# Routing the second round's 64 tiles as four groups of 16 instead of one of 32 and two of 16

### What does this kernel compute?

```python
def _L0_ffn_ref(x, norm_weight, gate_w, w1, b1, w2, b2):
    t = x * rsqrt(mean(x * x, -1) + 1e-6) * norm_weight
    gate_logits = tokens @ gate_w.T                 # 8 experts
    gate_scores, expert_idx = top_k(gate_logits, 2)
    routing_weights = softmax(gate_scores)
    # every token: the two picked experts' w2(gelu(w1 t + b1)) + b2, weighted and summed
    return x + out

x = x + a_ref(layernorm(x), ...)      # gated scan
x = x + _L0_ffn_ref(layernorm(x), ...)
x = x + b_ref(layernorm(x), ...)      # 16 heads, elu + 1 features, causal sums, divided
x = x + _L0_ffn_ref(layernorm(x), ...)
```

### What does the change do?

The second round's tiles are split into four groups of 16 (24 steps each) with a table of its own for each, so the second round has 96 expert steps instead of 88. The routing of the first three groups is spread over steps 18 to 31 of layer B (before: two routings, steps 21 to 26 and 29 to 31 and after). The last four quads' logits are computed in expert steps 0 to 3 instead of 0 to 8, and the last group is routed in steps 4 to 12 instead of 9 to 17. The order on GpSimd is four scatters, then four gathers. The steps after which `combine` runs are new.

```diff
-    for rnd, t0, tiles, bank in ((0, 0, HT, 0), (0, HT, HT, 1), (1, 0, HT, 0), (1, HT, PT, 1), (1, HT + PT, PT, 2)):
+    for rnd, t0, tiles, bank in ((0, 0, HT, 0), (0, HT, HT, 1), (1, 0, PT, 0), (1, PT, PT, 1), (1, 2 * PT, PT, 2), (1, 3 * PT, PT, 3)):
...
-    BANKS = 3
+    BANKS = 4
...
-    ROUTE_2, ROUTE_3 = 21, 29
+    COUNT_STEP = {2: 20, 3: 23, 4: 30}
...
             scatter(4)
+            scatter(5)
             wait_stored(2)
-            for q in (3, 4):
+            for q in (4, 5):
                 pool.wait_ge(scattered[q], 16 * 2 * GROUPS[q].tiles)
             gather(2, 0, GROUPS[2].tiles)
...
+            wait_stored(5)
+            gather(5, 0, GROUPS[5].tiles)
...
-                    if n == ROUTE_2 + 1:
-                        count(2, 1)
-                    if n == ROUTE_3 + 1:
-                        count(3, 1)
+                    for q in (2, 3, 4):
+                        if n == COUNT_STEP[q]:
+                            count(q, 1)
...
-                        if m == 0:
-                            copy_logits(12, 7, 3 * P)
-                        if m == 2:
-                            copy_logits(13, 7, 3 * P)
-                        if m == 6:
-                            copy_logits(14, 7, 3 * P)
                         if m == 8:
-                            copy_logits(15, 7, 3 * P)
-                            dve.wait_ge(f_logits_copied, QUADS)
+                            route_bases(5)
...
+                        if m < 4:
+                            copy_logits(12 + m, 7, 3 * P)
+                        if m == 3:
+                            dve.wait_ge(f_logits_copied, QUADS)
+                        if m == 4:
+                            route_first(5)
+                        if m == 5:
+                            route_second(5)
+                        if m == 7:
+                            route_counts(5, 7)
...
-                elif q == 3:
-                    combine_after = {13: 0, 15: 1, 22: 2}
...
                 else:
-                    combine_after = {1: 3, 9: 4, 11: 5, 19: 6, 21: 7}
+                    combine_after = {3: {17: (2, 0), 19: (2, 1)},
+                                     4: {3: (2, 2), 5: (2, 3), 13: (3, 0), 15: (3, 1)},
+                                     5: {1: (3, 2), 3: (3, 3), 11: (4, 0), 13: (4, 1)}}[q]
...
-            for c in range(GROUPS[3].tiles // QUAD):
-                combine(3, c)
-            for c in range(GROUPS[4].tiles // QUAD):
+            for c in range(2, PART_CHUNKS):
                 combine(4, c)
+            for c in range(PART_CHUNKS):
+                combine(5, c)
```

More of the change, by code:

```diff
@@ L333, in logits_of @@
         def logits_of(q):
-            buf = tile_inc_all[:, :] if GROUPS[q].rnd == 0 else xnT[:, 1, :]
-            tiles = GROUPS[q].tiles
-            return buf[:, 0:tiles * E].rearrange("p (t e) -> p t e", e=E)
+            g = GROUPS[q]
+            buf, t0 = (tile_inc_all[:, :], 0) if g.rnd == 0 else (xnT[:, 1, :], g.t0)
+            return buf[:, t0 * E:(t0 + g.tiles) * E].rearrange("p (t e) -> p t e", e=E)
         def ranks_psum(q, bank):
@@ L348, in row_of @@
                 return t_rows[:, GROUPS[q].t0 + i, :]
-            if q == 2:
-                return t_rows[:, i, :]
-            return got[:, q - 3, i, :]
+            if q < 4:
+                return t_rows[:, GROUPS[q].t0 + i, :]
+            return got[:, q - 4, i, :]
         def group_of(t):
@@ L753, in experts @@
                     pe.wait_ge(f_turned_copied, 13)
-                    pe.wait_ge(r_counts_copied, 4)
+                    pe.wait_ge(r_counts_copied, 5)
                 turn(0, 0)
@@ L763, in experts @@
                             turn_quad(13, 6)
+                        if m == 1:
+                            logit_quad(13, 7, 3 * P)
+                            turn_quad(14, 6)
                         if m == 2:
-                            logit_quad(13, 7, 3 * P)
-                        if m == 4:
-                            turn_quad(14, 6)
-                        if m == 6:
                             logit_quad(14, 7, 3 * P)
                             turn_quad(15, 6)
-                        if m == 8:
+                        if m == 3:
                             logit_quad(15, 7, 3 * P)
-                        if m == 11:
-                            count(4, 7)
+                        if m == 6:
+                            count(5, 7)
                 else:
@@ L795, in project @@
                     wait(pe, f_turned_copied, quads_through(m - 2))
-                    if m == ROUTE_2 + 3:
-                        pe.wait_ge(r_counts_copied, 3)
+                    for q in (2, 3):
+                        if m == COUNT_STEP[q] + 2:
+                            pe.wait_ge(r_counts_copied, q + 1)
                     for k in range(2):
@@ L1045, in norm_quad @@
                         act.wait_ge(scattered[0], 16 * 2 * GROUPS[0].tiles)
-                    if i == 0 and q == 3:
+                    if i == 0 and q == 4:
                         act.wait_ge(combined, HALVES * CHUNKS)
@@ L1091, in experts @@
                             copy_quad(13, 6)
+                            norm_quad(14)
                         if m == 1:
-                            norm_quad(14)
-                        if m == 3:
+                            copy_quad(14, 6)
                             norm_quad(15)
-                        if m == 4:
-                            copy_quad(14, 6)
-                        if m == 6:
+                        if m == 2:
                             copy_quad(15, 6)
@@ L1101, in experts @@
                             residual(m - 8)
-                        if m == 12:
-                            exponential(4)
+                        if m == 7:
+                            exponential(5)
                 else:
@@ L1196, in step @@
                         norm_quad(quad_at(n + 1))
[L1197 to L1200, removed]
+                    for q in (2, 3, 4):
+                        if n == COUNT_STEP[q]:
+                            exponential(q)
                 act.wait_ge(scaled_b, 1)
@@ L1592, in experts @@
+                        if m == 4:
+                            route_first(5)
+                        if m == 5:
+                            route_second(5)
+                        if m == 7:
+                            route_counts(5, 7)
                         if m == 8:
-                            copy_logits(15, 7, 3 * P)
-                            dve.wait_ge(f_logits_copied, QUADS)
+                            route_bases(5)
                         if m == 9:
-                            route_first(4)
+                            route_ranks(5)
@@ L1597, in experts @@
                         if m == 10:
-                            route_second(4)
+                            slots_of(5, 0)
                         if m == 11:
[L1600 to L1608, removed]
@@ L1609, in experts @@
-                        if m == 17:
-                            route_steps(4)
-                elif q == 3:
-                    combine_after = {13: 0, 15: 1, 22: 2}
[L1613 to L1617, removed]
-                else:
-                    combine_after = {1: 3, 9: 4, 11: 5, 19: 6, 21: 7}
+                            slots_of(5, 1)
@@ L1620, in experts @@
+                        if m == 12:
+                            route_steps(5)
+                else:
+                    combine_after = {3: {17: (2, 0), 19: (2, 1)},
+                                     4: {3: (2, 2), 5: (2, 3), 13: (3, 0), 15: (3, 1)},
+                                     5: {1: (3, 2), 3: (3, 3), 11: (4, 0), 13: (4, 1)}}[q]
                     for m in range(steps):
@@ L1622, in experts @@
                         if m in combine_after:
-                            combine(2, combine_after[m])
+                            combine(*combine_after[m])
             def combine(q, c):
@@ L1735, in after_add @@
                     if n == 19:
-                        b_roots(3)
-                    if n == ROUTE_2:
-                        dve.wait_ge(f_logits_copied, 8)
[L1739 to L1745, removed]
+                        route_second(2)
+                    if n == 20:
+                        b_refine()
+                    if n == 21:
+                        route_bases(2)
+                    if n == 22:
+                        dve.wait_ge(f_logits_copied, 8)
+                        route_first(3)
+                    if n == 23:
+                        f_refine(3)
+                    if n == 24:
+                        route_bases(3)
                     if n == 25:
@@ L1748, in after_add @@
                     if n == 26:
-                        route_steps(2)
-                    if n == ROUTE_3:
+                        slots_of(3, 1)
+                    if n == 27:
+                        route_steps(3)
+                    if n == 29:
```

(45 more changed lines are left out.)

### Where does the old version spend its time?

The page is one execution under the profiler, slowest core; times in us unless marked ns, Lnnn a source line. Parts: engine busy times, 40 slices in busy tenths (PEclk is TensorE's granted clock), DMA queues, the critical chain, the costliest instruction groups (busy, mean ns, idle before and its releaser), DMA issues.

```text
span 997.2 us, 22371 instructions
## 1 busy us (share of the span) xinstructions
PE 770.3 (77%) x6527; PEld 597.9 (60%) x6528; DVE 579.0 (58%) x1712; ACT 563.1 (56%) x1379; POOL 579.3 (58%) x619
## 2 busy tenths in 40 slices
PE   0956854699998779898799997898896999878600
PEld 0534422599897666565466664566496898777500
DVE  5695695233335647868767768867734433444532
ACT  0325624477576457576488865886565677545300
POOL 5400777777477797887700000477773656777774
PEclk9977887799999989899799999999988999989955
DMA  8950111466565411111000000011243555545542
GB/s 250 369 222 4 50 53 51 132 184 187 154 186 163 135 62 52 33 33 52 4 1 3 2 2 2 31 52 52 88 136 95 158 177 164 167 138 153 159 142 76
DMA packets 80199, 104.03 MB, mean 104 GB/s; under 512 B 14409, under 2 KB 67553, under 8 KB 78433
## 3 DMA queue, kind: packets, MB, share of 16 engines
q1 hardware_dynamic: 60688, 66.08, 20.9%
q0 software_dynamic: 16384, 33.59, 11.0%
q10 hardware_dynamic: 3024, 3.09, 1.1%
HBM read 46.09 MB, written 56.62 MB: 103 GB/s over the span
## 4 chain that ended last, share of the span: by engine, by line
PE 51%; POOL 16%; DVE 12%; issue 11%; ACT 5%; DMA 2%; ACTq 1%; DVEq 0%; POOLq 0%; SPq 0%
PE ps L727 15%; PE ps L739 14%; POOL tok_rows L523 12%; PE ps L847 4%; PE ps L718 3%; PE ps L868 3%; POOL got L538 3%; PE ps L852 2%; PE ps L799 1%; DVE t_rows L1670 1%; DVE stats L1378 1%; DMA x<-in_L_attn_a_x 1%; PE ps L879 1%; PE ps L707 1%; DVE yq L1389 1%
## 5 line engine op out<-in xcount | busy, mean ns | idle before, releaser
L523 POOL DMA_INDIRECT tok_rows<-t_rows,slot x192 | 187.6, 977 | 250.5 <-DVE slot L1517 192.6
L538 POOL DMA_INDIRECT got<-exp_rows,slot x256 | 246.9, 964 | 97.7 <-issue 86.3
L1078 ACT ACTIVATE hT<-ps,w1s 128x256 f32<-128x256 f32 x336 | 140.9, 470 | 122.5 <-PE ps L727 121.1
L727 PE MATMUL ps<-tT,w1s 128*128 128x256 f32 x672 | 182.5, 396 | 33.1 <-issue 26.4
L739 PEld LDWEIGHTS ps<-w2T,hT 128*128 128x128 f32 x1344 | 180.9, 196 | 11.9 <-issue 3.1
L739 PE MATMUL ps<-w2T,hT 128*128 x1344 | 182.5, 280 | 1.1 <-ACT hT L1078 0.4
L1550 DVE TENSOR_TENSOR o_sb<-ps,b_all 128x256 f32<-128x256 f32 x168 | 71.4, 425 | 162.0 <-PE ps L739 151.4
L727 PEld LDWEIGHTS ps<-tT,w1s 128*128 128x128 f32 x672 | 119.1, 198 | 47.6 <-issue 29.1
L1670 DVE TENSOR_TENSOR t_rows<-ps,causal 128x1024 f32<-128x1024 f32 x64 | 78.2, 1221 | 39.4 <-PE ps L847 39.0
L1542 DVE COPY w1s<-w1T 128x258 f32 x168 | 56.8, 338 | 71.5 <-issue 59.3
L868 PE MATMUL ps<-t_rows,vx 128*32 128x128 f32 x2048 | 70.9, 280 | 21.0 <-DVE t_rows L1670 17.8
(11 more groups left out here) (193 smaller groups left out, 1194.4 us busy)
## 6 DMA issues: line engine op xcount, KB each, us to landing
ts<-tok_rows SPq DMA_DIRECT2D x168, 128.0 KB
exp_rows<-o_sb SPq DMA_DIRECT2D x168, 128.0 KB
tok_rows<-got SPq DMA_DIRECT2D x13, 1024.0 KB, 13.4
got<-exp_rows,slot POOLq DMA_INDIRECT x256, 2.5
out_x<-x SPq DMA_DIRECT2D x8, 512.0 KB, 4.3
tok_rows<-t_rows,slot POOLq DMA_INDIRECT x192, 2.2
got<-in_L_ffn_w ACTq DMA_DIRECT2D x1, 1024.0 KB, 13.9
tok_rows<-got,slot POOLq DMA_INDIRECT x64
```

Of the source, the lines that this page charges most:

```text
L523: pool.indirect_dma_start(tok_rows[g.bank], bass.IndirectOffsetOnAxis(ap=slot[:, k, t:t + 1], axis=0), row_of(q, i), None).then_inc(scatte ...
L538: pool.indirect_dma_start(got[:, k, t % HT, :], None, exp_rows[g.bank], bass.IndirectOffsetOnAxis(ap=slot[:, k, t:t + 1], axis=0)).then_in ...
L727: last = nc.tensor.matmul(ps[:, 2 + b, c * SLOTS:(c + 1) * SLOTS], w1s[:, j, c * P:(c + 1) * P], tT[:, b, :], start=True, stop=True)
L1078: last = nc.scalar.activation(hT[:, b, c, :], ps[:, 2 + b, c * SLOTS:(c + 1) * SLOTS], ACT.Gelu, bias=w1s[:, j, HID + c:HID + c + 1])
```

### How long did it take before?

| | before |
|---|---|
| median of 3 runs | 1010.09 us (997.13 to 1012.47) |
| profiled execution: its time, its span | 998.89 us, 997.2 us |
| PE busy | 770.3 us (77%) |
| PEld busy | 597.9 us (60%) |
| DVE busy | 579.0 us (58%) |
| ACT busy | 563.1 us (56%) |
| POOL (GpSimd) busy | 579.3 us (58%) |
| share of the chain that ended last | PE 51%, POOL 16%, DVE 12%, issue 11% |

### What was predicted before the run?

TensorE was taken to set the time in the second round's expert steps, busy 57.72 of 60 us. Terms +18.5, +2, -1.6 and -3 gave about +16 us on 1010, so 1025 us, range 1010 to 1036.

### Faster or slower?

The kernel now needs 3.2% more time.

The changed kernel took 1030.61 us (median of 6 runs, 1026.95 to 1038.94) where the kernel before took 1005.14 us (6 runs, 997.13 to 1012.47). The ratio is 1.0315, interval [1.027, 1.036]: slower by about 31 us. The ratio counts only the runs of each kernel that were not in a slower state of the chip, so it is larger than the quotient of the two medians, which differ by 25.5 us. The forecast was 1025 us, about 1.5% above the 1010 us of before, with "within 2%" as the likeliest case.

A forecast was written before the change was run, and what follows sets the result against it.

The forecast's parts named there:

- within 2%: Whole kernel: time stays within 2% of before, given 57%; slower by over 2% had 40%, faster 3%.
- the largest term: Second round's expert steps: eight added padded steps without tokens at 2.1 to 2.5 us each, 17 to 20 us.
- the combines and the third routing: Expert steps and layer B: two more combines and a third routing, small VectorE work, cost 1 to 3 us together.
- the first load: First expert step: TensorE's 1.6 us wait for its load goes, as the first group's scatter ends earlier; -1.6 us.
- the tail: After the last expert step: last group still 16 tiles, so the tail keeps its length but for 2 to 3 us.
- The gate work of the first expert steps: First expert steps: the logits and last routing are the same work, only moved; no term in the sum.
- The other side: Start of expert steps: 62 us stretch reaches the next one's pace, returning some 11 us; with smoother gathers, level at about 1008 us.
- The wait for the last picks: Expert steps: TensorE's 4.8 us wait for the last routing's picks moves to an earlier step and stays.

### Why was the prediction wrong?

The forecast was +16 us on 1010 and the kernel lost about 31 us (ratio 1.0315, interval [1.027, 1.036]). That the measured 1030.61 us lies within the range of 1010 to 1036 is partly luck: the 1010 us were a median of three runs, and six runs gave 1005.14. The direction was right and so was the largest term. What failed is that all else the change does was priced at -2.6 us together (+2 for the combines and the third routing, -1.6 for the first load, -3 for the tail, nothing for the first expert steps and for a boundary more), and by the traces it costs some 15 us.

The main cause of the measured outcome is that four groups need 96 expert steps where three needed 88: eight more at 1.975 us each are 15.8 us, about half of the loss by the traces. With eight empty steps put into the kernel before and nothing else changed, the expert steps grew by 16.5 us in the trace, the tail gave back 2.3 us, and the kernel took 0.94% more (0.55 to 1.33%), 9.4 us, which is nearer a third. The rest is made of places where VectorE's and ScalarE's small work holds up TensorE or comes with a lower clock of it:

| part | us, by the traces | shown by |
|---|---|---|
| eight more expert steps | +15.8 | empty steps alone: +16.5 in the steps |
| layer B, steps 20 to 25, at a lower clock | +6.1 | 67.15, 67.15 and 68.65 us under the old routing, 73.24 and 72.96 under the new |
| first group's picks in layer B, steps 18 and 19 | +0.55 | 21.89 to 21.90 us in three traces of the old routing, 22.44 to 22.45 in three of the new |
| logits and last routing packed into steps 0 to 12 | +5.3 | that schedule alone in the kernel before: 59.2 us against 53.5, kernel +0.8% (0.41 to 1.19%) |
| two more combines among the steps | +4.1 | timeline: 2.05 us each; two others moved out: their steps 5.9 us shorter, ratio 1.0229 instead of 1.0315 |
| one more boundary between groups | +1.9 | start times of the steps' outputs in the trace; no run varied it |
| tail | -2.5 | last group's first gather starts 3.1 instead of 5.7 us after the last output |

They sum to 31.2 us; the traces, without the untouched stretches ahead, give 30.5. The 0.8 us too much lie in the combines and the boundary, which are priced here at 6.0 us, while the steps after the first 18 grew by 5.3 us beyond their number. Point by point, with what was forecast in bold:

- **Eight steps cost 17 to 20 us.** The mechanism was right and the term somewhat too large. The pitches of 2.1 and 2.5 us had been got by dividing a stretch by its matmuls, but the first stretch also held a boundary between groups, and the second a boundary and four combines. The start-to-start distance of one instruction that occurs once in each step gives 1.975 us at once.
- **Two more combines and a third routing cost 1 to 3 us together, since layer B's TensorE is busy 62.73 of 69 us.** This is the step that failed most: by the traces it is 4.1 us for the combines and 6.1 us for layer B (6.7 with steps 18 and 19). The stretch that I read, 643 to 712 us, is for the most part not where the new routing lands. That is mainly steps 20 to 25, from 591 to 658 us, where TensorE was busy 56.68 of 67.15 us and VectorE 53.39: there TensorE already waited for VectorE, 10.0 us in all, while the granted clock held at 1.00. With 28 more VectorE instructions in the stretch the clock averaged 0.91 and the same matmuls took 6.1 us more, while the waits for VectorE stayed at 10.4 us. With the second group's picks left out of the changed kernel, 11 instructions, the clock was 0.95 and the stretch 68.38 us, so 4.9 of the 6.1 us had gone, although the new scatters on GpSimd ran on. In the Trainium skill, "TensorE: Matmul & The Clock Gate", section "Part 1: The HAM clock gate", the throttled state is called the default and activity what releases it; by that rule, idle gaps bring the clock down. The traces agree in part: in the changed kernel a slice with TensorE busy 1.65 of 4 us at clock 1.00 is followed by slices at 0.67 and 0.50, but in the kernel before two slices running, with 2.23 and 1.48 of 4 us, are followed by clock 1.00.
- **The gate work of the first expert steps is only moved.** It was priced at zero, but packed tighter it costs 5.3 us. TensorE waits three times 0.8 us for VectorE's copy of a quad's logits, because each quad is now followed at once by the next; and ScalarE's `exp` of the routing now stands in the same step as the VectorE work that it needs, no longer one step behind it, so that ScalarE waits 3.06 us instead of 0.36 and the step takes 5.1 us instead of 2.3. The first shows in TensorE's waits, the second in the timelines; neither was undone by itself. The wait for the last picks stayed, as forecast (4.5 us, before 4.8).
- **The other side: the denser start brings the 62 us stretch to the pace of the next one.** The opposite happened. That stretch got through 264 instead of 316 matmul instructions, at the same clock of 0.89. The 11 us that this was to give back were misread too: the next stretch did 401 matmuls in 60 us, and 316 at that pace are 47.3 us, which would be 14.7 us less.
- **The earlier scatter gives back 1.6 us.** The wait for the load went away, and nothing was gained: from layer B's last exponential to the first `o_sb` it took 26.27 instead of 26.39 us. In the changed kernel TensorE stands 2.45 us at about the same place, ahead of the first up matmul, with no releaser shown, and in both kernels it was near the clock's lower level in the last 6 us (0.50 before, 0.53 changed). What set the time there is not shown.
- **The tail gives back 2 to 3 us, since the last group's first gather followed within about 3 us of the last output.** The size was right (2.5 us), the reading was not, so this is luck: that gather belonged to the group before. The last group's own gathers began 5.7 us after the last output, when GpSimd's unbroken row was through with the groups ahead. In the changed kernel GpSimd stood idle and began them 3.1 us after it.
- A boundary more was not in the sum: about 1.9 us.

What stays open: with empty steps alone the runs gave 9.4 us (5.5 to 13.3) and the trace 14.2, so each part is surer as a stretch of a trace than as a share of the median. What makes the clock fall in layer B is open too: by these traces it isn't how idle TensorE is alone, and the three traces under the old routing were not all alike, one being 1.5 us longer at clock 0.95. So the change's part there is 4.3 to 6.1 us, and the run without the second group's picks, one trace of 68.38 us at clock 0.95, is as long as that old one.

### What carries over to other kernels?

Splitting work into more groups that are each padded to a worst case adds padded steps, one drain and fill for each boundary, and the fixed VectorE and ScalarE work of each group; multiply all of them out before counting what an earlier start may give. Take the pitch of a step from the starts of an instruction that occurs once in it, and read the idle time of the slices into which the new work will fall, not of the neighbouring ones. Where one engine waits at the end anyway, move its work there: two combines moved behind the last step left the tail at 53.4 us (53.2 before the move), and among the steps they had cost 4 to 6 us. And where an instruction needs another engine's result, leave a step between the two, as the old schedule did for `exp`.

### What was not expected of the hardware?

The granted clock of a stretch came back nearly the same from run to run: 1.00 and 1.00 (with one 0.95) under the old routing and 0.91 and 0.91 under the new one, at stretches of 67.15 and 67.15, and 73.24 and 72.96 us. A few microseconds of other engines' work can thus come with a loss larger than themselves: 11 VectorE instructions of 0.3 us each, some 3.3 us, came with 4.9 us, in one trace each with and without them.
